# Attention scores from parts of q and k stacked in four slots per head, with the negative maximum as a row, from the second group on

### Which function is being tuned?

```
x = x + lora(x)
q, k, v = projections of s + b_self and of x + b_prev
score_prev = q @ k.T * SCALE          # 16 heads, 128 x 128 each, masked by length
score_self = (q * k_self).sum(-1) * SCALE
weights = softmax([score_prev, score_self])
x = x + (weights[:-1] @ v + weights[-1] * v_self) @ Wo + bo
x = x + three expert terms, mixed by a gate      # 128 -> 512 -> 128 each
x = x + expert and shared terms, mixed by a gate
```

### What was edited?

From group 1 on, the scores are made from stacked tiles. In each group of 32 partitions a head has 8 features of four slots. k_stack holds in its slots the high part of k, the low part, the high part again, and one row of -1; q_stack holds the high part of q twice, the low part, and one row for the maxima, zero while S runs. One float32r matmul of 32 rows and 128 columns makes a head's scores, in S with q_stack as weights, in E with k_stack as weights. ScalarE makes the high parts, VectorE the low parts; SyncE's queue stores them to DRAM (save), loads them in slot order (stack), writes zeros to the row of maxima, and later copies the maxima into that row (mrow). The masked copies of q, k and the maxima go, except in group 0, whose k_heads and q_heads now lie in ring buffers 1 to 4; these are filled with experts later. Within a group of 32 partitions the features of q and k are now ordered by feature, then head. The projection and what follows moves earlier in the schedules; in group 1, S moves later. GpSimd clears q_stack and writes the row of -1 at the start.

```diff
-    {0: [f("split2")], 1.5: [a("lora2"), a("split_s")], 2: [a("split_x")], 2.5: [a("proj"), p("load")],
-     3.5: [f("high_w", 2)], 4: [a("self")], 4.5: [f("split_w", 2)], 5: [a("S", 0), a("M", 0)], 5.5: [a("M", 1)], 6.5: [a("q_heads", 0), a("q_heads", 1)],
-     7: [f("high_w", 3)], 7.5: [f("split_w", 3)], 8: [a("S", 1), a("M", 2)], 8.5: [a("M", 3)], 9.5: [a("q_heads", 2), a("q_heads", 3)],
-     11: [f("hid", 0), a("proj_v", 0), f("logit", 0), a("S", 2), f("soft", 0), a("proj_v", 1), f("mix2"), a("M", 4)],
-     12.5: [a("M", 5)], 12.75: [f("high_w", 4)], 14: [a("S", 3), f("split3"), a("M", 6)], 14.5: [a("M", 7)],
-     15: [a("mexp")], 15.75: [a("mt")], 16: [*heads(a, "m_heads"), a("self_sub")],
+    {0: [f("split2")], 1.5: [a("lora2"), a("split_s")], 2: [a("split_x")], 2.5: [a("proj"), a("proj_v", 0), p("load")],
+     3: [a("k_high"), a("q_high"), a("k_low"), a("q_low"), a("save")], 3.5: [a("stack")], 4: [a("self")], 4.5: [f("high_w", 2)],
+     5: [f("split_w", 2)], 6.5: [f("high_w", 3)], 7: [f("split_w", 3)], 8.5: [a("proj_v", 1)], 10: [a("S", 0), a("M", 0)], 10.5: [a("M", 1)],
+     11: [f("hid", 0), f("logit", 0), a("S", 1), f("soft", 0), f("mix2"), a("M", 2)], 12: [a("M", 3)],
+     12.5: [a("S", 2), a("M", 4)], 13: [a("M", 5)], 13.5: [f("high_w", 4)], 14: [a("S", 3), f("split3"), a("M", 6)], 14.5: [a("M", 7)],
+     15: [a("mexp")], 15.75: [a("mt"), a("mrow")], 16: [a("self_sub")],
...
-     6.5: [a("mt"), l("mix3", 3)], 7: [a("m_heads", 0), a("m_heads", 1)],
-     7.5: [a("m_heads", 2), a("m_heads", 3), a("self_sub")],
...
+    6.5: [a("mt"), a("mrow"), l("mix3", 3)], 7.5: [a("self_sub")]}
...
-     21.5: [p("lora2")], 22: [p("split_s")], 22.5: [p("split_x")], 24.5: [p("proj"), p("proj_v", 0), p("proj_v", 1)],
-     27: [p("self")], 28: [p("q_heads", 0)], 28.5: [p("q_heads", 1)], 29: [p("q_heads", 2)], 29.5: [p("q_heads", 3)],
-     30: [p("S", 0), p("M", 0)]}))
+     20: [p("lora2")], 20.5: [p("split_x"), p("split_s")], 22: [p("proj"), p("proj_v", 0), p("k_high"), p("q_high"), p("k_low"), p("q_low")],
+     22.5: [p("proj_v", 1), p("save")], 24.5: [p("self"), p("stack")],
+     30: [p("S", 0), p("M", 0)]}
 
...
         s_self = s2
         v_sb = sb("v_sb", [P, NB, P])
-        k_heads = sb("k_heads", [P, J, NB, P])
-        q_heads = sb("q_heads", [P, J, NB, P])
+        k_heads = ring[:, 1:3].rearrange("p n (u b t) -> p (n u) b t", u=J // 2, b=NB)
+        q_heads = ring[:, 3:5].rearrange("p n (u b t) -> p (n u) b t", u=J // 2, b=NB)
+        k_stack = sb("k_stack", [P, J, NB, P], F32R)
...
+        def rows_of(parts, part):
+
+            cells = parts.rearrange("j s d g b t -> (j s d g b t)")[part * P * NB * P:(part + 1) * P * NB * P]
+            return cells.rearrange("(p n) -> p n", p=P)
+
+        zeros = q_parts.rearrange("j s d g b t -> (j s d g b t)")[2 * P * NB * P:(2 * P + G * J) * NB * P].rearrange("(g n) -> g n", g=G)
+
+        def every(tile, first, step):
+
+            return tile[first::step].rearrange("m j b t -> m (j b t)")
+
...
+            def save(i, _):
+                wait(sp, k_stacked, K_STACKS * (i - 1))
+                wait(sp, act_k_hi, i)
+                sp.dma_start(rows_of(k_parts, 0), flat(x1_hi).bitcast(F32)).then_inc(k_saved, 16)
+                wait(sp, dve_k_lo, i)
+                sp.dma_start(rows_of(k_parts, 1), flat(x1_lo).bitcast(F32)).then_inc(k_saved, 16)
+                wait(sp, q_stacked, Q_STACKS * (i - 1))
+                wait(sp, act_q_hi, i)
+                sp.dma_start(rows_of(q_parts, 0), flat(s2_hi).bitcast(F32)).then_inc(q_saved, 16)
+                wait(sp, dve_q_lo, i)
+                sp.dma_start(rows_of(q_parts, 1), flat(s2_lo).bitcast(F32)).then_inc(q_saved, 16)
+
+            def stack(i, _):
+                wait(sp, pe_st, 4 * i + 1)
+                if i == 1:
+                    sp.wait_ge(setup_stack, 2)
+                    sp.wait_ge(zeros_saved, 16)
+                wait(sp, k_saved, SAVES * i)
+                once = rows_of(k_parts, 0).rearrange("(m j) n -> m (j n)", j=J)
+                sp.dma_start(every(k_stack, 0, 2).bitcast(F32),
+                             once.unsqueeze(1).broadcast_to([G * DH, 2, J * NB * P])).then_inc(k_stacked, 16)
+                sp.dma_start(every(k_stack, 1, 4).bitcast(F32),
+                             rows_of(k_parts, 1).rearrange("(m j) n -> m (j n)", j=J)).then_inc(k_stacked, 16)
+                if i > 1:
+                    sp.dma_start(q_stack[MAX_ROW::J * DH].rearrange("g j b t -> g (j b t)").bitcast(F32),
+                                 zeros).then_inc(zeroed, 16)
+                wait(sp, q_saved, SAVES * i)
+                for slot in range(3):
+                    sp.dma_start(every(q_stack, slot, 4).bitcast(F32),
+                                 rows_of(q_parts, slot // 2).rearrange("(m j) n -> m (j n)", j=J)).then_inc(q_stacked, 16)
+
+            def mrow(i, _):
+                wait(sp, dve_mt, i + 1)
+                wait(sp, pe_s, 4 * i)
+                sp.dma_start(q_stack[MAX_ROW::J * DH].rearrange("g j b t -> g j (b t)").bitcast(F32),
+                             mt[0::DH].rearrange("p b t -> p (b t)").bitcast(F32)).then_inc(m_stacked, 16)
 
...
+            nc.gpsimd.memset(q_stack[:].bitcast(F32), 0.0).then_inc(setup_stack, 1)
...
+            def late_masks(i, _):
+
+                pool.wait_ge(setup_row, 1)
+                pool.wait_ge(const_in, 16)
+                nc.gpsimd.tensor_tensor(k_stack[:].rearrange("p j b t -> p (j b) t"),
+                                        all_sum.unsqueeze(1).broadcast_to([P, J * NB, P]),
+                                        row_mask[:, 0:1].unsqueeze(2).broadcast_to([P, J * NB, P]),
+                                        ALU.mult).then_inc(setup_stack, 1)
+
...
             def S(i, b):
                 if b == 0:
-                    wait(pe, dve_k_heads, i + 1)
+                    wait(pe, k_stacked, K_STACKS * i)
+                    wait(pe, q_stacked, Q_STACKS * i)
+                    wait(pe, zeroed, 16 * (i - 1))
                     wait(pe, act_self, i + 1)
                     wait(pe, act_proj, 5 * i + (3 if i == 1 else 5))
                 else:
                     wait(pe, dve_max, 8 * i + 2 * b)
-                for g in range(G):
-                    rows = slice(J * DH * g, J * DH * (g + 1))
-                    last = nc.tensor.matmul(scores(i, b)[:, g], q[rows, b], k_heads[rows, :, b, :], start=True, stop=True)
+                for jj in range(J):
+                    for g in range(G):
+                        rows = slice(J * DH * g, J * DH * (g + 1))
+                        last = nc.tensor.matmul(bank_a[g][:, jj * P:jj * P + P], q_stack[rows, jj, b], k_stack[rows, jj, b],
+                                                start=(jj == 0), stop=(jj == J - 1), skip_group_check=True)
                 last.then_inc(pe_s, 1)
...
             def E(i, b):
-                E_keys(i, b)
-                E_max(i, b)
-
-            def E_keys(i, b):
                 if b == 0:
-                    wait(pe, dve_q_heads, J * i)
+                    wait(pe, m_stacked, 16 * i)
                     wait(pe, dve_max, 8 * (i + 1))
                 else:
                     wait(pe, act_exp, 8 * i + 2 * b)
-                for g in range(G):
-                    rows = slice(J * DH * g, J * DH * (g + 1))
-                    nc.tensor.matmul(bank_a[g], keys[rows, b], q_heads[rows, :, b, :], start=True, stop=False)
-
-            def E_max(i, b):
-                if b == 0:
-                    wait(pe, act_m_heads, J * (i + 1))
-                for g in range(G):
-                    rows = slice(J * DH * g, J * DH * (g + 1))
-                    last = nc.tensor.matmul(bank_a[g], ones[rows], m_heads[rows, :, b, :], start=False, stop=True)
+                for jj in range(J):
+                    for g in range(G):
+                        rows = slice(J * DH * g, J * DH * (g + 1))
+                        last = nc.tensor.matmul(bank_a[g][:, jj * P:jj * P + P], k_stack[rows, jj, b], q_stack[rows, jj, b],
+                                                start=(jj == 0), stop=(jj == J - 1), skip_group_check=True)
                 last.then_inc(pe_st, 1)
...
-            def m_heads_(i, jj):
-                wait(act, dve_mt, i + 1)
-                nc.scalar.activation(flat(m_heads[:, jj]), flat(mt).bitcast(F32), ACT.Copy,
-                                     scale=max_mask[:, jj:jj + 1]).then_inc(act_m_heads, 1)
-
...
+            def k_high(i, _):
+                wait(act, dve_keys, i + 1)
+                wait(act, pe_proj, 5 * i + 1)
+                high(x1_hi[:], keys[:]).then_inc(act_k_hi, 1)
+
+            def q_high(i, _):
+                wait(act, act_proj, 5 * i + 3)
+                wait(act, pe_proj, 5 * i + 4)
+                high(s2_hi[:], q[:]).then_inc(act_q_hi, 1)
...
-                for jj in range(J if i else J // 2):
```

(110 more changed lines are left out.)

### What does the profiler show before the change?

The page is one execution under the profiler, slowest core; times in us unless marked ns, Lnnn a source line. Parts: engine busy times, 40 slices in busy tenths (PEclk is TensorE's granted clock), DMA queues, the critical chain, the costliest instruction groups (busy, mean ns, idle before and its releaser), DMA issues.

```text
span 655.2 us, 12470 instructions
## 1 busy us (share of the span) xinstructions
PE 634.5 (97%) x4662; PEld 476.8 (73%) x4662; DVE 397.9 (61%) x829; ACT 336.4 (51%) x540; POOL 137.7 (21%) x199
## 2 busy tenths in 40 slices
PE   8969999999999999999999999999999999999996
PEld 6447676576787768777687767877687776979785
DVE  5887744874566638665566745676386655542426
ACT  3835375537545374544736375453745447354442
POOL 2211030036002430026002070024300260006000
PEclk9979899999999999999999999999999999999999
DMA  7044042013160313404061131603134040604100
GB/s 276 16 162 165 13 161 99 18 35 126 66 210 1 113 49 138 138 2 144 17 230 47 35 126 65 210 1 108 55 136 139 1 141 5 226 33 146 63 3 17
DMA packets 20147, 61.16 MB, mean 93 GB/s; under 512 B 3380, under 2 KB 3832, under 8 KB 20088
## 3 DMA queue, kind: packets, MB, share of 16 engines
q1 hardware_dynamic: 19224, 60.05, 27.0%
q10 hardware_dynamic: 864, 0.32, 0.2%
HBM read 58.26 MB, written 2.10 MB: 92 GB/s over the span
## 4 chain that ended last, share of the span: by engine, by line
PE 85%; DVE 8%; ACT 4%; issue 2%; POOL 0%; DVEq 0%; ACTq 0%; POOLq 0%
PE banks L902 14%; PE banks L935 13%; PE banks L655 13%; PE banks L660 12%; PE banks L656 11%; PE banks L743 4%; PE banks L852 4%; PE banks L828 3%; DVE m_nat L1361 2%; PE banks L957 2%; ACT m_heads L1090 2%; ACT h_hi L1144 1%; PE banks L727 1%; PE banks L690 1%; PE banks L696 1%
## 5 line engine op out<-in xcount | busy, mean ns | idle before, releaser
L1426 DVE SCALAR_TENSOR_TENSOR h_lo<-banks,h_hi 128x512 fp32r<-128x512 f32 x160 | 110.2, 689 | 130.6 <-ACT h_hi L1144 130.2
L1144 ACT ACTIVATE h_hi<-banks 128x512 fp32r<-128x512 f32 x160 | 95.7, 598 | 107.7 <-PE banks L660 103.7
L902 PEld LDWEIGHTS banks<-x,ring 128*128 128x128 f32 x768 | 94.7, 195 | 21.6 <-issue 11.6
L902 PE MATMUL banks<-x,ring 128*128 128x128 f32 x768 | 104.8, 282 | 1.6 <-DVE x L1515 0.8
L935 PE MATMUL banks<-h_ex,ring 128*128 128x128 f32 x768 | 103.6, 278 | 0.0
L935 PEld LDWEIGHTS banks<-h_ex,ring 128*128 128x128 f32 x768 | 94.5, 192 | 6.2 <-ACT h_ex L1141 2.1
L1361 DVE TENSOR_REDUCE m_nat<-banks 128x8 f32<-128x1024 f32 x64 | 76.5, 1217 | 26.5 <-PE banks L743 25.6
L1141 ACT ACTIVATE h_ex<-banks,wab_g 128x512 f32<-128x512 f32 x64 | 44.0, 688 | 68.0 <-PE banks L902 67.6
L1085 ACT ACTIVATE probs<-banks 128x1024 f32<-128x1024 f32 x64 | 64.4, 1026 | 26.6 <-PE banks L835 25.4
L655 PE MATMUL banks<-x_hi,sh_hi 128*128 128x512 f32 (+1 forms) x168 | 74.1, 441 | 0.0
L655 PE MATMUL banks<-h_hi,sh_hi 128*128 128x512 f32 x160 | 70.1, 438 | 0.4
(11 more groups left out here) (187 smaller groups left out, 921.3 us busy)
## 6 DMA issues: line engine op xcount, KB each, us to landing
ring<-experts SPq DMA_DIRECT2D x96, 512.0 KB, 4.1
x<-xT SPq DMA_DIRECT2D x8, 256.0 KB, 2.8
s<-sT SPq DMA_DIRECT2D x8, 256.0 KB, 3.6
out<-x SPq DMA_DIRECT2D x7, 256.0 KB, 2.0
ring<-shared SPq DMA_DIRECT2D x3, 512.0 KB, 6.3
outs<-shared SPq DMA_DIRECT2D x2, 512.0 KB, 8.1
wraw<-wqkvo SPq DMA_DIRECT2D x1, 256.0 KB, 5.1
const<-consts ACTq DMA_DIRECT2D x1, 256.0 KB, 5.6
```

The costliest lines, as they stand in the source:

```text
L902: last = nc.tensor.matmul(bank[:, cc * P:cc * P + P], ring[:, n % RING, cc * P:cc * P + P], src, start=True, stop=True)
L1144: nc.scalar.activation(dst, bank_h[u % 2], ACT.Relu).then_inc(act_unit, 1)
L1426: nc.vector.scalar_tensor_tensor(h_lo[:, u % 2], bank_h[u % 2], 0.0, h_hi[:, u % 2].bitcast(F32), ALU.max, ALU.subtract).then_inc(dve_lo, 1)
```

### How long did it take before?

| what | value |
|---|---|
| time, median of 3 | 657.36 us (656.9 to 657.7) |
| profiled execution, its own time | 656.96 us |
| span of its records | 655.2 us |
| TensorE busy (matmuls) | 634.5 us, 97% |
| TensorE weight loads | 476.8 us, 73% |
| VectorE, ScalarE, GpSimd busy | 397.9, 336.4, 137.7 us |
| share of TensorE in the chain that ended last | 85% |
| S matmuls in that chain (line 743) | 4% |
| moved by DMA | 61.16 MB, mean 93 GB/s |

### What was predicted before the run?

The prediction took TensorE, 97% busy, to bound the kernel: 657 us less 34 us of shorter score matmuls plus 8 us of waits from transfers and spacing gave 631 us, range 618 to 650 us, faster at 0.88.

### What happened to the run time?

The kernel now needs 1.3% less time.

The changed kernel took 648.42 us (median of 5, 642.94 to 650.56) beside 656.9 us before: a ratio of 0.9867, 95% interval 0.9844 to 0.989. It is faster by 8.5 us (1.3%), where 26 us were forecast. The profiled execution is the quickest of the five, 642.94 us with a span of 641.2 us. The five executions differ in one more thing, the mean granted TensorE clock: 0.975 in the profiled one, 0.967 and 0.966 at 648.42 and 647.89 us, 0.960 at 650.12 and 650.56 us; in the profiled execution of before it was 0.989.

A forecast was written before the change was run, and what follows sets the result against it.

The forecast's parts named there:

- What bounds the kernel: Where the change acts, TensorE was taken as the bound, busy 97% of the span, with scores standing between expert units.
- The size of the blocks: Scores and transposed scores, 1.07 and 1.42 us a tile, were each to take 0.64 us, saving 1.21 us a tile.
- the milder miss that was named: Single-pass score matmuls keep four-pass pace at 128 columns: only about 0.35 us a tile saved, ending near 655 us.
- All on the path: The whole TensorE saving in 28 tiles of groups 1 to 7, 34 us, was claimed to shorten the kernel.
- off the path: VectorE and ScalarE lose eight and four masked copies a group and gain two each; no time was counted for this.
- What comes back: TensorE waits for transfers before scores and transposed scores, plus tighter spacing in groups 1 and 2: 8 us in all.
- transfers: Two round trips for k and q parts, one for the maxima; TensorE expected to wait about 1 us a group.
- spacing: Tighter spacing of scores and maxima in groups 1 and 2, counted within the 8 us, without its own figure.
- The late loads that were named: Round trips, 2.75 MB a group, land late; TensorE waits 6 us in each of seven groups: 665 us; slower given 0.09.
- the two misses that were named for the slow side: Round trips landing late, 665 us, and single-pass scores keeping four-pass pace, near 655 us; neither given its own chance.

### Why was the forecast wrong in size?

The main cause, for some 13 of the 25 us that are missing: two of a group's four transposed score blocks, those of its third and fourth tile, stand in the gate stretch, from the last shared-expert pass of unit 11 to the first expert matmul of unit 12. Its length is set by a chain through ScalarE and VectorE, so making the blocks shorter, and putting the third tile's block behind the gate matmuls, emptied TensorE there, and the emptied stretch in turn let the granted clock fall to 1.2 GHz. The stretch went from 6.22 us to 5.90 us although 1.61 us of matmuls left it. Filling its two waits with useless matmuls left it at 5.91 us, kept the clock at 1.00 in all six groups, and took the kernel from 646.58 to 641.02 us on one chip. Some 11 us more went in groups 1 and 2, where scores and maxima stand too close together.

- **What bounds the kernel** (TensorE, 97% busy): right over the span, but an average. In the gate stretch TensorE had been just busy enough to hide the chain of copy, gate matmuls, softmax and mix. That stretch had no slack to give.
- **The size of the blocks** (four row groups side by side, paced by weight loads at 0.11 us, 0.64 us a block): right. 0.61 and 0.59 us were measured, 1.29 us a tile, 36 us in all; the milder miss that was named, four-pass pace at 128 columns, didn't come. Sixteen weight loads one behind the other at 0.11 us would be 1.8 us. The Trainium skill, "TensorEngine Tiling (Array Packing)", section "Key Properties", says that different tiles can run weight loads and matmuls in parallel; the block of 0.6 us agrees.
- **"All on the path"**: this is the step that failed. Of the 36 us, 1.29 us in each of six groups, 7.7 us, lay in the gate stretch and didn't shorten the kernel; where the clock held they ended as waits (0.69 us for ScalarE's copy, 0.48 us for the mix). Part of it is the order: with the third tile's block put ahead of the gate matmuls again, a group without a fall took 72.23 us in place of 72.70 us, 0.47 us less.
- **VectorE and ScalarE "off the path"** failed with it: TensorE waited 4.9 us for ScalarE's copies, 5.1 us for VectorE's maxima and 3.6 us for its mix in the quickest execution (before: 0.8, 0.7 and nothing).
- **What comes back** was put at 8 us, by transfers and by spacing. It was some 25 us. The late loads that were named, 6 us in each of seven groups, didn't come: no matmul waited for the stored and reloaded parts of q and k (2.70 MB a group by the pages, 80.03 - 61.16 MB over seven groups; 2.75 MB were put down). The row of maxima held up TensorE for 2.1 us, 1.3 us in group 1 and 0.7 us in group 2. The spacing was undersized. Up to the end of group 1, 7.0 us are missing (it ended at 121.85 us, before at 120.01 us, and four tiles should have saved 5.2 us): waits of 2.2 us for the mix and 2.0 us for the maxima, the row of maxima, and a longer stretch at 1.2 GHz (granted clock 0.72, 0.50 and 0.76 in the windows of 5 us from 75 to 90 us; before 0.80, 0.86 and 1.00). Moving scores and maxima apart there took 2.8 us off the group. As far as the times go, this crowding is in part the price of the round trips: group 1's scores began at 61.50 us before, but the last loads of its parts were issued only at about 63 us, and the scores begin at 69.50 us; no run measured that part by itself. In group 2, scores a unit apart wait for the maxima for 1.63, 0.48 and 0.95 us, 3.1 us, which was seen in the trace alone.
- **The clock** wasn't in the sum at all. It is worth 5.6 us, by the filled kernel; in the profiled execution beside it the four groups with a fall took 1.0, 1.0, 2.5 and 1.1 us longer than the same groups filled. The old kernel with only the gate matmuls moved ahead of the scores, so that it waits 0.69 us in six groups, lost 8.1 us, twice what the waits add up to, with the clock falling in two of the six. The wait alone is no switch: with the third tile's block of scores ahead of the gate matmuls the 0.69 us was gone, 0.26 and 0.29 us stood instead, and the clock still fell in two of six groups.

Together: 7.7 us in the gate stretches, 5.6 us of clock behind them, 7.0 us up to the end of group 1, 3.1 us and 0.7 us in group 2, are 24.1 of the 25.3 us between the 36.1 us of matmuls and the 10.8 us that the repeated comparison gave (657.39 against 646.58 us). The 7.0 us hold the scatter of the start, as the same code reached the end of group 1 at 121.49 to 123.63 us in four executions; from the first matmul of group 1's projections on, 7.4 us are missing (69.00 us in place of 66.78 us). The rest is not traced, and the split in group 1 between waits and clock isn't measured apart. With the third tile's block ahead of the gate matmuls, the scores of group 1 moved apart and a projection put back into group 1's stretch the kernel took 637.86 us.

That 648.42 us still lies within 618 to 650 us is luck: neither of the two misses that were named for the slow side came, and the fall of the clock, which did, was named nowhere.

### What carries over to other kernels?

A saving on the busiest engine counts only where that engine is what ends the stretch: before adding up blocks, find those that stand beside a serial chain of the other engines, and ask what will fill the hole. When work gets shorter there, move other work in with it, first of all to keep the clock. When two steps are merged into one, ask what the first of them had covered where it stood. If executions of one kernel scatter more than those of the kernel before, compare their granted clocks before looking for a cause in the code.

### What did the runs show of the hardware?

The clock fell behind short idle times. In the changed kernel no wait in the gate stretch of groups 2 to 7 was longer than 0.69 us, TensorE was busy for 4.31 of the 5.00 us from 240 to 245 us, in which one of these waits lies, and still the clock went to 1.2 GHz for some 3 us, in three of six groups in one execution and four in another, there once for some 7 us (granted clock 0.65 and 0.66 in the two windows of 5 us from 315 us on). A fall cost 1.0 us a group (73.68 us in place of 72.70 us), in one case 2.5 us (75.19 us). The Trainium skill, "TensorE: Matmul & The Clock Gate", section "A second HAM failure mode: psum-queue depth-cycling", tells of a kernel whose frequent micro-idles between groups of matmuls make the clock swing; these traces agree. The Trainium skill, "TensorE: Matmul & The Clock Gate", section "Why this matters for your kernels", ties a drop to one long idle gap between bursts of matmuls; here the measurement decides, and it shows falls with no wait over 0.69 us in the stretch.
